# Mixture of experts over sorted rows: gathering the sorted rows once without padding, with masked tile-expert steps

## The edit

- Sorted rows have no padding: 4,096 rows make 32 tiles. GpSimd gathers each tile once into `got`; the sync queue stores it to `sorted_d` and loads a tile from there for each step. A tile that holds rows of several experts is processed once for each, so that the number of steps stays 32 + 15 = 47. Rows that are not the step's expert's are sent to spare rows of `y_d`.
- Each step's tile and expert come from a table (`sorted_steps`, `owned_rows`); VectorE makes each step's scatter addresses in that step (`destinations`).
- The second norm, the transposes and the logits come up to three steps earlier; ranks, positions and one-hots (two a step) are put into steps 15 to 22 instead of 18 to 33.
- All eight steps of the fourth shared chunk stand behind the sorted steps. Expert weights use 13 slots in turn; each sorted step waits only for the experts that it may need. The last six sets of weights are split during the sorted steps, before it was three.
- `ysb` has 8 buffers instead of 4.

```diff
-T2 = (TOPK * TOK + E2 * (P - 1)) // P
+T2 = TOPK * NT + E2 - 1
-N2 = T1 + CA * NT + BEFORE
+N2 = T1 + CA * NT
 N3 = N2 + T2
-N = N3 + NT - BEFORE
+N = N3 + NT
...
+        LOGITS, RANKS, ONE_HOTS, TABLES = T1 + 4, T1 + 5, T1 + 6, T1 + 11
+        NORM = {t: n for t, n in enumerate((7, 8, 9, 10, 11, 12, 12, 13))}
...
+        LATE_AT = {N2 + i + m: (u, m) for i, u in ((1, 16), (4, 17), (11, 18), (20, 19), (29, 20), (34, 21)) for m in range(3)}
...
+        def needed_at(e):
+
+            least = max(0, TOPK - (E2 - e)) * NT
+            return least + e if e else 0
...
+            def store_sorted(t):
+                sp.wait_ge(s_gath[t % RG], 16 * (t // RG + 1))
+                sp.dma_start(sorted_d[t * P:(t + 1) * P, :], got[:, t % RG, :]).then_inc(s_sorted[t % RG], 16)
+
+            for t in range(RG):
+                store_sorted(t)
+            for j in range(T2):
+                if j in later:
+                    load_unit(later[j])
+                t = sp.value_load(tile2[0:1, 1, j:j + 1], min_val=0, max_val=NS - 1)
+                if j < NS:
+                    sp.wait_ge(s_sorted[j % RG], 16 * (j // RG + 1))
+                if j >= RX:
+                    sp.wait_ge(s_xt, GB + j - RX + 1)
+                sp.dma_start(rows_of(j), sorted_v[:, bass.ds(t, 1), :].rearrange("p o d -> p (o d)")).then_inc(s_row[j % RX], 16)
+                if j + RG < NS:
+                    store_sorted(j + RG)
...
-            for j in range(EARLY):
-                gather_sorted(j)
-            for j in range(T2 + 4):
-                if j < G:
-                    gather_sorted(EARLY + j)
-                    gather_sorted(EARLY + G + j)
-                if EARLY + RING <= j + RING < T2:
-                    gather_sorted(j + RING)
-                if j >= 4:
-                    scatter(j - 4)
+            pool.wait_ge(s_routed, 1)
+            for t in range(AHEAD):
+                sort_tile(t)
+            for j in range(T2):
+                scatter(j)
+                if j + AHEAD < NS:
+                    sort_tile(j + AHEAD)
...
-                    j = n - N2
-                    if j == 0:
-                        for u in (POOL_LO[-1], 2 + CH + LATE - 1):
-                            wait_unit(pe, u)
-                    if j % NT == 0 and 1 <= j // NT < TOPK:
-                        wait_unit(pe, 2 + CH + LATE + j // NT - 1)
+                    for e in range(E2):
+                        if needed_at(e) == n - N2:
+                            wait_unit(pe, FIRST + e)
...
+                if 0 <= n - ONE_HOTS < TOPK:
+                    for i in (0, 1):
+                        r = 2 * (n - ONE_HOTS) + i
+                        one_hots(2 + r, r * NT // 2, NS, C_ROW2)
...
+            def destinations(j):
+
+                if j == 0:
+                    v.wait_ge(s_et, 1)
+                    v.wait_ge(s_routed, 1)
+                t = v.value_load(tile2[0:1, 1, j:j + 1], min_val=0, max_val=NS - 1)
+                v.scalar_tensor_tensor(didx[:, j:j + 1], inv[:, bass.ds(t, 1)], owned[:, j:j + 1], spare[:, j:j + 1], ALU.mult, ALU.add).then_inc(s_dest, 1)
```

More of the change, by code:

```diff
@@ L37 @@
 T1 = NT + E1 - 1
-T2 = (TOPK * TOK + E2 * (P - 1)) // P
-J1, J2 = T1 + 1, T2 + 1
-BEFORE = NT // 2
-N2 = T1 + CA * NT + BEFORE
+T2 = TOPK * NT + E2 - 1
+J1 = T1 + 1
+NS = TOPK * NT
+N2 = T1 + CA * NT
 N3 = N2 + T2
-N = N3 + NT - BEFORE
+N = N3 + NT
 GB = T1 + NT
-YB = T1 + NT + BEFORE
-LATE = E2 - TOPK + 1
 G = 4
-EARLY = G + NT
-RING = 8
+RX = 8
+RY = 8
+RG = 8
+AHEAD = 14
 S1 = 6
@@ L59 @@
 SB = 2
-SHARED_SLOT = [12, 13, 14, 16]
+SHARED_SLOT = [12, 13, 11, 13]
+SLOTS = 14
 ALU = mybir.AluOpType
@@ L73 @@
 C_START = C_THR + S1
-C_END = C_START + J2
+C_END = C_START + NS
 R_RANK, R_TOT, R_INV = 160, 288, 432
@@ L84, in moe_kernel @@
     xn_d = nc.dram_tensor("xn_d", (TOK, D), F32).ap()
-    y_d = nc.dram_tensor("y_d", ((TOPK * NT + T2) * P, D), F32).ap()
+    sorted_d = nc.dram_tensor("sorted_d", (NS * P, D), F32).ap()
+    y_d = nc.dram_tensor("y_d", ((NS + T2) * P, D), F32).ap()
     with ExitStack() as ctx:
@@ L128, in moe_kernel @@
         gidx = sb("gidx", [P, NT], I32)
-        gidx2 = sb("gidx2", [P, J2], I32)
-        didx = sb("didx", [P, J2], I32)
+        gidx2 = sb("gidx2", [P, NS], I32)
+        inv = sb("inv", [P, NS])
+        didx = sb("didx", [P, T2], I32)
+        owned = sb("owned", [P, T2])
+        spare = sb("spare", [P, T2])
         tile1 = sb("tile1", [P, 2, J1], I32)
-        etile = sb("etile", [P, J2], I32)
+        tile2 = sb("tile2", [P, 2, T2], I32)
         ident = ca[:, 0:P]
@@ L138, in moe_kernel @@
         cw = at("cw", [P, E1, 2, KD * D], 8 * SLOT * 4, F32R)
-        off = [10 * SLOT * 4]
+        room = used[0]
+        off = [room]
         def tmp(name, shape, dt=F32):
@@ L157, in moe_kernel @@
         eq = tmp("eq", [P, NT * E2])
+        eq4 = tmp("eq4", [P, TOPK * NT * E2])
         sel = tmp("sel", [P, NT * E2], F32R)
@@ L170, in moe_kernel, with tiles @@
         start = tmp("start", [P, TOPK * NT])
-        started = tmp("started", [E2, J2], F32R)
+        edge = tmp("edge", [P, E2])
+        tm = tmp("tm", [P, 4, T2])
+        tm3 = tmp("tm3", [P, T2, E2 - 1])
         bm = tmp("bm", [P, 2, NT // 2, P], F32R)
-        am = tmp("am", [P, 2, NT // 2, J2], F32R)
-        inv = tmp("inv", [P, 2, J2])
-        xn = at("xn", [P, NT, D], 15 * SLOT * 4)
+        am = tmp("am", [P, 2, NT // 2, NS], F32R)
+        xn = at("xn", [P, NT, D], 10 * SLOT * 4)
+        ring = [room]
+        def tiles(name, n):
+            here, ring[0] = ring[0], ring[0] + n * D * 4
+            assert ring[0] <= total
+            return at(name, [P, n, D], here)
+        rows = tiles("rows", RX - G)
+        got = tiles("got", RG)
+        ysb = tiles("ysb", RY)
         fin = at("fin", [P, NT, TOPK, D], 0)
@@ L210, in moe_kernel @@
         s_zero = sem("packed_gap_zeroed")
[L211 to L215, removed]
+        s_idx2, s_et, s_routed = sem("sorted_rows_known"), sem("sorted_steps_known"), sem("routing_temporaries_free")
+        s_dest = sem("destinations_ready")
+        s_gath = [sem(f"tile_gathered{i}") for i in range(RG)]
+        s_sorted = [sem(f"tile_sorted{i}") for i in range(RG)]
+        s_row = [sem(f"sorted_rows_in{i}") for i in range(RX)]
+        s_scat = [sem(f"y_scattered{i}") for i in range(RY)]
         s_fin = [sem(f"results_in{i}") for i in range(NT)]
@@ L245, in y_group @@
             if second(n):
-                return YB + n - N2
+                return GB + n - N2
             c, t = shared_step(n)
-            return T1 + t if c < CA else T1 + NT + t + (T2 if n >= N3 else 0)
+            return T1 + t if c < CA else GB + T2 + t
         def y_edges(n):
@@ L265, in x_slot @@
                 return NT - 3 + g % 3
-            return g - T1 if g < GB else (g - GB) % 2
+            return g - T1 if g < GB else NT + (g - GB) % 2
+        X_AT = {t: n for t, n in enumerate((9, 9, 10, 11, 12, 13, 13, 14))}
         def x_at(n):
@@ L271, in x_at @@
                 return [1, 2]
-            if n < GB - 2:
+            if n + 2 < T1:
                 return [n + 2]
-            return [GB + n + 2 - N2] if second(n + 2) else []
+            if second(n + 2):
+                return [GB + n + 2 - N2]
+            return [T1 + t for t in X_AT if X_AT[t] == n]
         def last_use(g):
@@ L281, in wait_y_read, with done_after @@
         def wait_y_read(eng, y):
-            if YB <= y < YB + T2:
-                eng.wait_ge(s_ysb, y - YB + 1)
+            if GB <= y < GB + T2:
+                eng.wait_ge(s_ysb, y - GB + 1)
             else:
-                eng.wait_ge(s_yacc, y + 1 - (T2 if y > YB else 0))
+                eng.wait_ge(s_yacc, y + 1 - (T2 if y > GB else 0))
         def rows_of(j):
[L290 to L310, removed]
+            return xg[:, j % RX, :] if j % RX < G else rows[:, j % RX - G, :]
+        LOGITS, RANKS, ONE_HOTS, TABLES = T1 + 4, T1 + 5, T1 + 6, T1 + 11
+        NORM = {t: n for t, n in enumerate((7, 8, 9, 10, 11, 12, 12, 13))}
+        SPLIT_AT = {-1: [0, 1, 2], 1: [3], 4: [4], 7: [5], 12: [6], 13: [7], 14: [8], 16: [9], 17: [10], 18: [11], 19: [12],
+                    22: [13], 24: [14], 26: [15]}
+        POOL_LO = [0, 2, 3, 4, 5, 6, 7, 8, 9, 10, 11, 12]
+        FIRST, NU = 2 + CA, 2 + CH + E2
+        HI_AT = {n - 2 + m: (u, m) for n, u in ((4, 4), (7, 5), (12, 6)) for m in range(3)}
+        LATE_AT = {N2 + i + m: (u, m) for i, u in ((1, 16), (4, 17), (11, 18), (20, 19), (29, 20), (34, 21)) for m in range(3)}
         HI_AT.update(LATE_AT)
         LO_AT = {n + 3: part for n, part in LATE_AT.items()}
+        def needed_at(e):
+            least = max(0, TOPK - (E2 - e)) * NT
+            return least + e if e else 0
+        def done_after(e):
+            return NT * (e + 1) + e + 1
         def wait_unit(eng, u):
@@ L319, in wait_unit, with chunk_unit @@
                 eng.wait_ge(s_wlo, u - sum(p < u for p in POOL_LO) + 1)
```

(179 more changed lines are left out.)

28 lines of the change are left out of this document (13 added, 15 removed).

## What the kernel has to compute

```python
x = x + tanh(g_xattn) * first(layernorm(x), token_ids, ctx)   # 4 experts, chosen by token id
x = x + tanh(g_ffn)   * second(layernorm(x))

# second: 16 experts of 176 hidden units, 4 chosen per token, and a shared MLP of 704
w      = top4(softmax(x @ router.T))
moe    = sum_e w[:, e] * (silu(x @ gate_e.T) * (x @ up_e.T)) @ down_e.T
shared = sigmoid(x @ se_gate.T) * (silu(x @ sg.T) * (x @ su.T)) @ sd.T
second = moe + shared
```

## The kernel as it stood

| | |
|---|---|
| time, median of 3 | 281.97 us (280.75 to 283.93) |
| profiled execution | 285.0 us, span 283.2 us |
| PE busy | 224.2 us (79%) |
| DVE busy | 185.1 us (65%) |
| POOL busy | 164.2 us (58%) |
| ACT busy | 140.7 us (50%) |
| chain that ended last | PE 37%, DVE 25%, POOL 10%, issue 10%, DMA 9%, ACT 5% |
| DMA | 35.05 MB, mean 124 GB/s |

### One profiled run, no edit

One profiled execution on the slowest core, in us unless ns is written; L12 is line 12 of the kernel. 1 busy time (PEld: TensorE's weight loads), 2 busy tenths in 40 slices (PEclk: granted clock), 3 DMA queues, 4 the chain that ended last, 5 costly groups with the idle time before them and its releaser, 6 DMA issues.

```text
span 283.2 us, 5421 instructions
## 1 busy us (share of the span) xinstructions
PE 224.2 (79%) x1472; PEld 205.7 (73%) x1472; DVE 185.1 (65%) x575; ACT 140.7 (50%) x398; POOL 164.2 (58%) x174
## 2 busy tenths in 40 slices
PE   2356768899958678879898499997999879995660
PEld 2355557799957568878797499996997769994440
DVE  0765458996599999978875366764454436547460
ACT  2223658787753144426573567664444346654110
POOL 0388625677741444237777557777777777650451
PEclk9995799999989999979999689999799979999895
DMA  6262334335522202226734413333334333226941
GB/s 171 78 216 78 127 126 115 116 122 209 187 98 90 89 12 79 88 88 201 253 111 109 166 58 102 105 112 95 100 108 106 95 104 105 96 78 212 355 154 37
DMA packets 15723, 35.05 MB, mean 124 GB/s; under 512 B 2960, under 2 KB 9232, under 8 KB 15696
## 3 DMA queue, kind: packets, MB, share of 16 engines
q1 hardware_dynamic: 8112, 18.19, 20.0%
q0 software_dynamic: 5280, 14.42, 16.8%
q10 hardware_dynamic: 2304, 2.10, 2.2%
HBM read 25.39 MB, written 8.26 MB: 119 GB/s over the span
## 4 chain that ended last, share of the span: by engine, by line
PE 37%; DVE 25%; issue 10%; POOL 10%; DMA 9%; ACT 5%; ACTq 1%; DVEq 0%; SPq 0%
PE psG L636 5%; PE psG L638 5%; PE psG L637 5%; DMA y_d<-ysb,didx 5%; DVE bm L866 4%; DVE hid L823 3%; POOL y_d L416 3%; POOL xg L412 2%; POOL xT L412 2%; PE psX L597 2%; DVE am L864 2%; PE psY L666 2%; PE psG L755 2%; PE psH L647 2%; PE psY L670 2%
## 5 line engine op out<-in xcount | busy, mean ns | idle before, releaser
L823 DVE TENSOR_TENSOR hid<-act,psG 128x176 f32<-128x176 f32 (+1 forms) x90 | 31.0, 344 | 61.0 <-ACT act L496 58.4
L402 POOL TENSOR_TENSOR W<-stage,W 128x256 fp32r<-128x256 f32 (+1 forms) x42 | 43.9, 1074 | 35.4 <-ACT W L483 35.4
L416 POOL DMA_INDIRECT y_d<-ysb,didx x47 | 45.9, 976 | 21.5 <-ACT ysb L521 11.4
L636 PE MATMUL psG<-W,xT 128*128 (+1 forms) x158 | 53.0, 336 | 1.4 <-DVE W L799 1.4
L496 ACT ACTIVATE act<-psG 128x176 f32<-128x176 f32 (+1 forms) x90 | 29.1, 323 | 49.0 <-PE psG L638 48.4
L638 PE MATMUL psG<-W,xT 128*128 (+1 forms) x158 | 52.8, 334 | 0.0
L637 PE MATMUL psG<-W,xT 128*128 (+1 forms) x158 | 52.7, 333 | 0.0
L504 ACT ACTIVATE hT<-psH 128x256 fp32r<-128x256 f32 x90 | 34.6, 384 | 10.6 <-PE psH L648 9.9
L647 PE MATMUL psH<-ca,hid 128*128 128x128 f32 x90 | 26.9, 299 | 15.0 <-DVE hid L823 14.8
L521 ACT ACTIVATE ysb<-psY 128x256 f32<-128x256 f32 x47 | 18.2, 386 | 30.0 <-DMA y_d<-ysb,didx 23.1
L666 PE MATMUL psY<-W,hT 128*128 (+1 forms) x79 | 30.2, 383 | 3.3 <-DVE xs L852 2.9
(11 more groups left out here) (156 smaller groups left out, 559.3 us busy)
## 6 DMA issues: line engine op xcount, KB each, us to landing
stage<-units SPq DMA_DIRECT2D x20, 608.0 KB, 3.8
fin<-y_d SPq DMA_DIRECT2D x8, 512.0 KB, 8.7
stage<-ctx_w SPq DMA_DIRECT2D x2, 512.0 KB, 6.0
xs<-xn ACTq DMA_DIRECT2D x8, 128.0 KB, 2.0
xn_d<-xn ACTq DMA_DIRECT2D x8, 128.0 KB, 1.7
y_d<-ysb,didx POOLq DMA_INDIRECT x47, 2.5
xg<-xn_d,gidx POOLq DMA_INDIRECT x23, 3.3
cb<-const_b SPq DMA_DIRECT2D x1, 367.0 KB, 3.4
```

Source lines behind the costliest of these rows:

```text
L402: ins = pool.tensor_tensor(dst, src, f32(hi), ALU.subtract)
L416: pool.indirect_dma_start(y_d, bass.IndirectOffsetOnAxis(ap=didx[:, j:j + 1], axis=0), ysb[:, j % 4, :], None).then_inc(s_scat[j % 4], 16)
L636: pe.matmul(o, xT[:, slot, 0, b], whi, start=(k == 0), stop=False)
L823: v.tensor_tensor(hid[:, u, 0:width], act[:, u, 0:width], psG[u][:, up:up + width], ALU.mult).then_inc(s_hid, 1)
```

## A guess before measuring

The prediction took GpSimd to bound the sorted steps and VectorE the routing ahead of them. Saving 12 us in sorted steps and 8 in front, losing 5 behind, gave 15 us saved: 267 us, range 257 to 279.

## Timing with the edit

Change in run time: +11.8%.

The changed kernel takes 316.2 us (median of 4, 314.79 to 317.96) against 282.5 us on the same chip: 1.118 times the kernel before, 95% interval 1.110 to 1.126. The forecast was 267 us.

A forecast was written before the change was run, and what follows sets the result against it.

The forecast's parts named there:

- 12 us saved was forecast: Sorted steps: 47 steps at 2.12 us instead of 2.38 were to save 0.26 us each, 12 us in all.
- The forecast's reading of the limit: Sorted steps: GpSimd's 2.55 us chain bound them before; with 32 gathers it needs about 83 us and falls below TensorE.
- 2.12 us a step: Sorted steps: predicted pace, above TensorE's undisturbed 1.99 us because VectorE gets a destination per step and more weight splits.
- run eight tiles ahead: Sorted steps: store and reload by the DMA queue were said to run eight tiles ahead; no separate cost was given.
- The forecast's way to slower: Sorted steps: three landings or VectorE's serial registers make each 2.6 us, adding 10 us: 288 us; slower had chance 0.09.
- 8 us saved was forecast: Ahead of the sorted steps: fewer steps and less waiting for weights, minus about 3 us for larger tables, save some 8 us.
- four steps fewer in front save about 7 us: Ahead of the sorted steps: four steps fewer stand there, worth about 7 us.
- only lets the later steps run freely: Routing ahead of the sorted steps: packing removes none of VectorE's work, which binds it, but frees later steps; no separate size.
- the wait for the last weights largely goes: Ahead of the sorted steps: the wait, with its 4.07 us load, largely goes because each expert is waited for by itself.
- 5 us was forecast: Behind the sorted steps: four moved steps cost about 1.75 us each, partly hidden by y stores and result reload: 5 us lost.
- the front's term: Ahead of the sorted steps: the part of the forecast sum that counted some 8 us saved.

## Looking back

### Why the prediction was wrong

**The main cause is a ring of waits that the change builds into the sorted steps; it costs 32 to 35 us.** In the order of the queues: scatter j on GpSimd waits for the copy of y of step j; gather j+14 stands behind that scatter; store j+14 on the sync queue waits for that gather; reload j+7 stands behind that store; TensorE transposes those rows before the outer product whose y is copied three steps after the first. Once round takes about 10.5 us for three steps, and TensorE needs only 2 us a step. With 15 gathers issued ahead of the first scatter in place of 14, the kernel fell from 316.2 to 301.8 us; with 24 to 280.9 us (profiled spans 313.0 and 281.5), its sorted steps to 96.9 us from 130.5. With 14 gathers, but the store two tiles ahead of the reload in place of eight, it took 280.6 to 286.9 us. The sync queue's waits for gathers in the sorted steps went from 41.9 us to 26.0 with 15 ahead, to none with 24 and to 3.8 with the store moved. Two different edits that open the same ring take away nearly all of the loss.

**Sorted steps: 12 us saved was forecast, 18.5 lost.** The forecast's reading of the limit fits the runs: GpSimd's 2.55 us for a gather and a scatter bound the steps before, and with fewer gathers TensorE binds. It reckoned 2.12 us a step; with the ring open the steps ran at 2.06, 15 us faster than before. (The change also gives y eight buffers instead of four, and in the kernel before ScalarE stood 23.1 us for y buffers that scatters had yet to free; which share of the 15 us belongs to the buffers was not separated.) The step that failed was the sentence that the store and reload by the sync queue "run eight tiles ahead". Buffers are eight deep, but a queue in order runs only as far ahead as its oldest waiting entry lets it. The entry between two reloads was a store whose gather waited for a scatter of a step just done. The Trainium skill says in "DMA: Bandwidth & Descriptors", Anatomy of one DMA — SWDGE (gpsimd) path, that a wait for a semaphore happens on the issuing sequencer before dispatch and not in the DMA engines; this trace agrees, with 41.9 us in which the sync queue's issuer stood before 18 stores while the reloads behind them, whose data lay ready, could not be issued.

**The forecast's way to slower was that each sorted step pays for three landings or for VectorE's registers, 288 us.** It had the right place and the wrong mechanism. With 24 gathers ahead the same landings, bytes and per-step destinations leave TensorE busy 95.75 of 96.90 us. Here the added latency hurt only while the ring held too few steps to cover it.

**The front: 8 us saved was forecast, 9.2 lost.** The change has four steps fewer there. Three differences add up to the loss, by rows of VectorE's timelines. The routing starts 3.1 us later although it was placed three steps earlier (80.0 us against 76.95): steps 10 to 14 took 18.9 us instead of 11.4, because early transposes waited in TensorE's queue for rows not yet normed (with the norm and the transposes back at their old steps they took 11.3). The routing itself takes 7.7 us less (to 121.2 us, 41.2 against 48.9). But from its end to the first sorted product pass 27.0 us instead of 13.1, and that is the largest part.

The forecast's step that failed there is that four steps fewer in front save about 7 us, while packing the routing "only lets the later steps run freely". What counts is how many steps are left when the routing ends. Spread out, the routing had 15 steps of TensorE go by beside it and left 5; packed, it has 7 go by and leaves 12, though it ended only 7.7 us shorter. These take 2.1 us each: seven steps more, about 15 us, against four steps fewer in all. The forecast's other step, that the wait for the last weights largely goes, put too much on a wait: TensorE stood 1.4 us for weights there, and in the kernel after it stands 1.7 us for rows in its place. Its waits from the routing's end to the first sorted product, before and after:

```profile
PE psG L636 <- DVE W L799: 1.4, 1, 1.4
PE psH L647 <- DVE hid L823: 0.2, 1, 0.2
```

```profile
PE psH L694 <- DVE hid L872: 3.8, 2, 3.6
PE psX L647 <- DMA xg<-sorted_d: 1.7, 1, 1.7
```

The rows come only just in time, since they now pass a gather, a store and a reload, and the sync queue stands first before weight set 17, then stores eight tiles, then reloads. The chain that ended last in the kernel after:

```profile
132.18 0.33 SPq L402
132.68 5.14 DMA sorted_d<-got
138.08 3.98 DMA got<-xn_d,gidx
142.07 0.33 SPq L419
...
143.16 2.58 DMA xg<-sorted_d
145.79 0.33 PE psX L647
```

The load of the weights is issued at 132.2 us (L402), the first stores stand behind them, a gather waits for the buffer that they free, and the rows of the second sorted step are transposed at 145.8 us, 24.6 us after the routing's end. In the kernel after, the twelve steps of TensorE fill nearly all of that time, so the rows and the steps left hold the front almost equally, and taking away one alone wins little. Runs with 24 gathers ahead show it: with the norm back at its old steps the stall there went, and the time stayed the same within noise (282.7 us against 280.9); with the one-hots spread over eight steps only eight steps were left and the time was 284.0 us; in these two TensorE then stood 3.1 and 5.0 us for rows. With the norm late and rows sent on sooner TensorE waited for no rows, and the first sorted product came 4.8 us sooner (146.6 us), although the whole kernel took 288.4 us, since its gathers then waited for buffers that the late stores free. That product was still 7.6 us later than before, with the routing ended at the same 125.8 us: ten steps instead of five stood behind it, and TensorE was busy 18.9 of 20.7 us.

**Behind the sorted steps: 5 us was forecast, 2.1 measured.** The four steps moved there take 1.78 us each, 7.1 in all, so 5.0 of them are hidden. The forecast put that down to the stores of y and the reload of results; no run separates these.

Altogether, with 24 gathers ahead the profiled spans give 15.1 us won in the sorted steps, 10.8 lost in front and 2.6 behind: 1.7 us won in all, and the timed runs, 0.995 times the kernel before with an interval of 0.988 to 1.002, show no difference clear of noise. So even without the ring the change would not have reached the forecast; in that run the front's term alone was off by some 19 us (8 saved was forecast, 10.8 lost).

### What to carry to other kernels

Before a buffer ring is counted as so many tiles of lookahead, follow one item through all queues back to its own start: each queue in order adds its neighbours' waits, and the smallest number of steps round the ring, times the pace, must exceed the time once round. Here 3 and 4 steps at 2 us did not cover 10.5 us and stalled, 9 and 13 did. A wait of many similar turns in the chain that ended last (here copy, scatter, gather, store, reload, transpose) is such a ring, and moving one constant by one step tells it from a price per step. When side work of one engine is packed into fewer steps, count the steps of the other engine that are left behind it: they no longer run in its shadow. Here seven more were left, about 15 us.

### What was not expected of the hardware

A small VectorE operation took four to six times as long while GpSimd computed. In the kernel after, the comparison `am` (L913) takes 1.14 to 1.78 us beside a split of weights on GpSimd, and 0.29 us without one. VectorE's timeline, then GpSimd's over the same stretch:

```profile
93.83 1.78 DVE L913 TENSOR_TENSOR am<-cb,start 128x128 fp32r<-128x128 f32 x1
...
98.25 0.29 DVE L913 TENSOR_TENSOR am<-cb,start 128x128 fp32r<-128x128 f32 x1
```

```profile
93.79 3.14 POOL L457 TENSOR_TENSOR W<-stage,W 128x704 fp32r<-128x704 f32 x3 [0.43 <-ACT W L531]
```

The Trainium skill, "SBUF — State Buffer", SBUF: two separate sides, calls the port pair that VectorE and GpSimd share an exclusive lock, taken also by VectorE operations with two SBUF inputs against a GpSimd operation that reads SBUF. The rows agree: the comparison began 0.04 us behind GpSimd's split and took 1.49 us more than alone. That this lock is the reason was not isolated by a run.

The first eight stores of 128 KB, issued in a row just behind a 608 KB load of weights on the same queue, took 4.7 to 6.4 us to land, where the median of all 32 stores is 2.1 us. Gathers were in flight too; which of these slowed the stores was not tested.
